# Splitting the third group's w1 rows into three bfloat16 parts as well

### What is the reference?

```python
def cond(inputs, initial_state):          # per batch row, along the sequence
    rates = relu(inputs) * 0.001
    c = initial_state[:, None, :] + cumsum(rates, axis=1)
    fl = floor(c)
    prev = concatenate([floor(initial_state)[:, None, :], fl[:, :-1, :]], axis=1)
    return (fl - prev) / 0.001            # few entries are not zero

def ffn(x, router_w, w1, w2):             # E = 8 experts, K = 2, capacity C, FFN 1024, H 256
    probs = softmax(x_flat @ router_w.T)
    top_v, top_i = top_k(probs, K); top_v = top_v / sum(top_v)
    for k in range(K):
        ...
        h = gelu(einsum('ech,ehf->ecf', expert_in, w1), approximate=False)
        y = einsum('ecf,efh->ech', h, w2)
        out = out + tok * (gate * keep)[:, None]

x = x + ffn(cond(x, cond_1024), router_w, w1, w2)    # x is 32 x 64 x 256 float32
```

### What was edited?

Group 2's rows are split as group 3's are, and its product is the sum of three bfloat16 products. Both splits are done in two halves of 512 columns, each with its own semaphore step. The storage of the three parts of group 2 is the place of group 0's used rows and the half of `floors` that is no longer read. On VectorE `rest_parts(2)` and `low_parts(2)` stand ahead of the chain of the pairs. On ScalarE the order of the copies around gelu changes: group 2's high and middle parts come ahead of `gelu(1)`, group 3's high parts behind `gelu(1)`, its middle parts behind `gelu(2)`.

```diff
--- before.py
+++ after.py
@@ -172,7 +172,7 @@
         ev_info = sb("ev_info", [P, ST, E, MI], BF16)
         ev_lane = sb("ev_lane", [P, ST, E, EVENTS], BF16)
         spare_theta = spare_sb[:, :, :].rearrange("p j c -> p (j c)")
-        ev_pair = sb("ev_pair", [P, D - 1, PAIRS])
+        ev_pair = sb("ev_pair", [P, D - 2, PAIRS])
         pair_map = sb("pair_map", [P, ST, E, HALF], BF16)
         w1_index = sb("w1_index", [P, D], I32)
         w1_got = sb("w1_got", [P, D, FFN])
@@ -182,7 +182,11 @@
             "p (d f n) -> p d f n", d=2, f=FC)
         x_whole = rate[:, 1, :, :]
         w1_parts = sb("w1_parts", [P, 3, FFN], BF16)
-        ev_pair_b = sb("ev_pair_b", [P, PAIRS], BF16)
+        ev_pair_b = sb("ev_pair_b", [P, 2, PAIRS], BF16)
+        used_rows = w1_got[:, 0, :].bitcast(BF16)
+        w1_split = {D - 2: [used_rows[:, 0:FFN], used_rows[:, FFN:2 * FFN],
+                            floors[:, 2:RING, :, :].rearrange("p r a c -> p (r a c)")],
+                    D - 1: [w1_parts[:, q, :] for q in range(3)]}
         w1_rest = rate[:, 2:RING, :, :].rearrange("p r a c -> p (r a c)")
         y = rate[:, 0, :, :]
         y_hi = sb("y_hi", [PAIRS, 2, H], F32R)
@@ -721,20 +725,24 @@
                 i = f - (FIRST_PARTS[n - 1] + 1 if n else 0)
                 return bank[2 + n][:, i * PAIRS:(i + 1) * PAIRS]
 
-            def last_hidden():
-
-                d = D - 1
-                pe.wait_ge(map_out, D)
-                pe.wait_ge(w1_hi_set, 1)
-                pe.wait_ge(w1_mid_set, 1)
-                pe.wait_ge(w1_lo_set, 1)
+            def split_hidden(d):
+
+                pe.wait_ge(map_out, d + 1)
                 for half in range(2):
-                    pe.wait_ge(h_done, 2 * (d - 3) + half + 1)
+                    n = 2 * (d - D + 2) + half + 1
+                    pe.wait_ge(w1_hi_set, n)
+                    pe.wait_ge(w1_mid_set, n)
+                    pe.wait_ge(w1_lo_set, n)
+                    if d == 2:
+                        pe.wait_ge(h_first_done, len(FIRST_PARTS))
+                    else:
+                        pe.wait_ge(h_done, 2 * (d - 3) + half + 1)
                     for i in range(CH):
                         f = half * CH + i
                         for q in range(3):
                             mm = nc.tensor.matmul(HID[d % 2][half][:, i * PAIRS:(i + 1) * PAIRS],
-                                                  w1_parts[:, q, f * P:(f + 1) * P], ev_pair_b[:, :], start=(q == 0), stop=(q == 2))
+                                                  w1_split[d][q][:, f * P:(f + 1) * P], ev_pair_b[:, d - D + 2, :],
+                                                  start=(q == 0), stop=(q == 2))
                     mm.then_inc(h_ready, 1)
 
             def hidden(d):
@@ -796,10 +804,10 @@
             project(0)
             take_pairs()
             hidden(1)
-            hidden(2)
+            split_hidden(2)
             project(1)
             combine(0)
-            last_hidden()
+            split_hidden(3)
             project(2)
             combine(1)
             project(3)
@@ -961,17 +969,32 @@
                 nc.scalar.activation(x_over[:, :, :].rearrange("p j c -> p (j c)"), x_sb[:, :, :].rearrange("p j c -> p (j c)"),
                                      ACT.Relu, bias=x_bound[:, 0:1], accum_out=faults[:, 0:1]).then_inc(x_seen, 1)
 
+            HF = FFN // 2
+
+            def high_parts(d):
+                act.wait_ge(w1_in[d], 16)
+                for half in range(2):
+                    at = slice(half * HF, (half + 1) * HF)
+                    nc.scalar.copy(w1_split[d][0][:, at], w1_got[:, d, at]).then_inc(w1_hi_set, 1)
+
+            def middle_parts(d):
+                for half in range(2):
+                    at = slice(half * HF, (half + 1) * HF)
+                    act.wait_ge(w1_rest_set, 2 * (d - D + 2) + half + 1)
+                    nc.scalar.copy(w1_split[d][1][:, at], w1_rest[:, at]).then_inc(w1_mid_set, 1)
+
             first_gelu()
-            act.wait_ge(w1_in[D - 1], 16)
-            nc.scalar.copy(w1_parts[:, 0, :], w1_got[:, D - 1, :]).then_inc(w1_hi_set, 1)
-            for d in range(1, D):
-                gelu(d)
-                if d == 1:
-                    act.wait_ge(w1_rest_set, 1)
-                    nc.scalar.copy(w1_parts[:, 1, :], w1_rest).then_inc(w1_mid_set, 1)
-                round_y(d - 1)
-                if d == 2:
-                    check_x()
+            high_parts(2)
+            middle_parts(2)
+            gelu(1)
+            high_parts(3)
+            round_y(0)
+            gelu(2)
+            middle_parts(3)
+            round_y(1)
+            check_x()
+            gelu(3)
+            round_y(2)
 
             act.wait_ge(verdict_set, 1)
             with act.If(act.value_load(verdict[0:1, 0:1]) != P * NV):
@@ -1123,7 +1146,7 @@
                 v.tensor_scalar(w1_index[:, d:d + 1], MAP[d][:, 0:1], MAP[d][:, 1:2], 2 * d * H - 1 + FAR, ALU.add, ALU.add).then_inc(indexed, 1)
 
             def pair_events(d):
-                v.tensor_scalar(ev_pair[:, d, :] if d < D - 1 else ev_pair_b[:, :], slot_off[:, 0:PAIRS], MAP[d][:, 2:3], None,
+                v.tensor_scalar(ev_pair[:, d, :] if d < D - 2 else ev_pair_b[:, d - D + 2, :], slot_off[:, 0:PAIRS], MAP[d][:, 2:3], None,
                                 ALU.is_equal).then_inc(map_out, 1)
 
             def take_y(d):
@@ -1186,19 +1209,35 @@
                                           None, ALU.is_equal)
                 ins.then_inc(pairs_mapped, 1)
 
+            HF = FFN // 2
+
+            def rest_parts(d):
+                if d > D - 2:
+                    dve.wait_ge(w1_lo_set, 2)
+                for half in range(2):
+                    at = slice(half * HF, (half + 1) * HF)
+                    dve.wait_ge(w1_hi_set, 2 * (d - D + 2) + half + 1)
+                    v.tensor_tensor(w1_rest[:, at], w1_got[:, d, at], w1_split[d][0][:, at], ALU.subtract).then_inc(w1_rest_set, 1)
+
+            def low_parts(d):
+                for half in range(2):
+                    at = slice(half * HF, (half + 1) * HF)
+                    dve.wait_ge(w1_rest_set, 2 * (d - D + 2) + half + 1)
+                    dve.wait_ge(w1_mid_set, 2 * (d - D + 2) + half + 1)
+                    v.tensor_tensor(w1_split[d][2][:, at], w1_rest[:, at], w1_split[d][1][:, at], ALU.subtract).then_inc(w1_lo_set, 1)
+
+            rest_parts(2)
+            low_parts(2)
             dve.wait_ge(pair_mm, 1)
             link(v.tensor_copy(pairs[:, :, :], pair_ps))
             link(v.tensor_tensor(pair_a[:, :], pairs[:, :, 0], pairs[:, :, 1], ALU.add))
             link(v.tensor_tensor(pair_gate[:, :], pair_a[:, :], pairs[:, :, 2], ALU.add))
             take_y(0)
-            dve.wait_ge(w1_hi_set, 1)
-            v.tensor_tensor(w1_rest, w1_got[:, D - 1, :], w1_parts[:, 0, :], ALU.subtract).then_inc(w1_rest_set, 1)
+            rest_parts(3)
+            rest_y(0)
             for d in range(D):
                 v.tensor_scalar(to_out[:, d, :], slot1[:, :], pairs[:, d, 3:4], None, ALU.is_equal).then_inc(paired, 1)
-            dve.wait_ge(w1_rest_set, 1)
-            dve.wait_ge(w1_mid_set, 1)
-            v.tensor_tensor(w1_parts[:, 2, :], w1_rest, w1_parts[:, 1, :], ALU.subtract).then_inc(w1_lo_set, 1)
-            rest_y(0)
+            low_parts(3)
 
             C = 1
             link(v.tensor_scalar(in_range[:, :], cond3[:, :], 0.0, None, ALU.is_ge))
```

### Where does the old version spend its time?

The page is one execution under the profiler, slowest core; times in us unless marked ns, Lnnn a source line. Parts: engine busy times, 40 slices in busy tenths (PEclk is TensorE's granted clock), DMA queues, the critical chain, the costliest instruction groups (busy, mean ns, idle before and its releaser), DMA issues.

```text
span 59.6 us, 1213 instructions
## 1 busy us (share of the span) xinstructions
PE 51.2 (86%) x399; PEld 30.9 (52%) x399; DVE 36.1 (61%) x146; ACT 29.9 (50%) x51; POOL 21.9 (37%) x66
## 2 busy tenths in 40 slices
PE   2999999999998799989899999999999999991000
PEld 1324365675442535434786699865876576560000
DVE  3399789994779756999897069798410061134000
ACT  0496999862577787190080078940299940000000
POOL 5799999397030710447777000000000000002720
PEclk9999999999999999999999999999999999999965
DMA  0499999999999999524789508989999999100220
GB/s 0 103 319 291 338 310 305 381 362 349 348 335 349 349 347 348 177 46 165 168 330 322 192 21 256 380 248 386 355 347 374 382 378 356 67 0 0 85 70 11
DMA packets 13545, 14.82 MB, mean 249 GB/s; under 512 B 648, under 2 KB 13040, under 8 KB 13536
## 3 DMA queue, kind: packets, MB, share of 16 engines
q1 hardware_dynamic: 12608, 12.62, 65.3%
q0 software_dynamic: 816, 2.01, 10.6%
q10 hardware_dynamic: 112, 0.07, 0.7%
HBM read 13.08 MB, written 2.36 MB: 259 GB/s over the span
## 4 chain that ended last, share of the span: by engine, by line
PE 67%; DMA 12%; DVE 6%; issue 5%; POOL 3%; ACTq 1%; POOLq 0%; DVEq 0%
PE bank L772 24%; PE bank L752 10%; PE bank L562 8%; DMA w_got<-in_L_ffn_w_dram,w_index 7%; DMA router_rows<-in_L_ffn_router_w_dram 5%; POOL out_dram L552 3%; PE bank L583 3%; PE bank L593 3%; PE bank L590 3%; PE bank L736 2%; PE bank L602 2%; PE bank L788 2%; ACTq L859 1%; PE bank L573 1%; DVE floors L1043 1%
## 5 line engine op out<-in xcount | busy, mean ns | idle before, releaser
L562 PE MATMUL bank<-ones_b 128*128 128x512 bf16 x49 | 14.6, 429 | 1.1 <-POOL ones_b L438 1.1
L772 PE MATMUL bank<-w_sb,spare_sb 128*64 128x256 f32 x128 | 14.7, 382 | 0.0
L772 PEld LDWEIGHTS bank<-w_sb,spare_sb 128*64 128x64 f32 x128 | 8.8, 137 | 4.5
L552 POOL DMA_INDIRECT out_dram<-floors,out_index x2 | 2.0, 1015 | 22.1 <-DVE floors L1234 21.8
L562 PEld LDWEIGHTS bank<-ones_b 128*128 128x128 bf16 x49 | 4.3, 105 | 5.4 <-issue 2.1
L1134 DVE TENSOR_SCALAR rate<-bank,pair_gate 128x256 f32<-128x256 f32 x4 | 1.9, 484 | 7.3 <-PE bank L772 7.2
L752 PE MATMUL bank<-ev_pair,w_got 128*128 128x128 f32 x48 | 5.9, 279 | 0.2 <-DMA w_got<-in_L_ffn_w_dram,w_index 0.2
L533 POOL DMA_INDIRECT w_got<-in_L_ffn_w_dram,w_index x4 | 4.1, 1022 | 5.1 <-ACT w_got L863 3.6
L752 PEld LDWEIGHTS bank<-ev_pair,w_got 128*128 128x128 f32 x48 | 5.5, 192 | 0.7 <-DMA w_got<-in_L_ffn_w_dram,w_index 0.6
L1034 DVE SCALAR_TENSOR_TENSOR x_lo<-x_sb,x_hi 128x512 fp32r<-128x512 f32 x7 | 4.9, 726 | 0.5 <-ACT x_hi L874 0.5
L874 ACT ACTIVATE x_hi<-x_sb 128x512 fp32r<-128x512 f32 x7 | 4.2, 628 | 0.5 <-DMA x_sb<-in_x_dram 0.5
(11 more groups left out here) (229 smaller groups left out, 88.9 us busy)
## 6 DMA issues: line engine op xcount, KB each, us to landing
w_sb<-in_L_ffn_w_dram SPq DMA_DIRECT2D x8, 1024.0 KB, 10.8
x_sb<-in_x_dram SPq DMA_DIRECT2D x8, 256.0 KB, 4.8
out_dram<-x_sb SPq DMA_DIRECT2D x1, 2048.0 KB, 14.8
cond<-in_cond_dram ACTq DMA_DIRECT2D x2, 32.0 KB, 2.1
w_got<-in_L_ffn_w_dram,w_index POOLq DMA_INDIRECT x4, 4.8
cond<-in_cond_dram SPq DMA_DIRECT2D x1, 32.0 KB, 1.9
x_rows<-in_x_dram,out_index POOLq DMA_INDIRECT x2, 4.1
out_dram<-floors,out_index POOLq DMA_INDIRECT x2, 2.9
```

The lines of the kernel that those rows point to most:

```text
L552: g.indirect_dma_start(out=out_rows[:, :], out_offset=bass.IndirectOffsetOnAxis(ap=out_index[:, t:t + 1], axis=0), in_=ffn_out[:, t, :], i ...
L562: nc.tensor.matmul(bank[2][:, 0:4 * P], ones_b[:, :], ones_b[:, :].unsqueeze(1).to_broadcast([P, 4, P]), start=True, stop=True)
L772: mm = nc.tensor.matmul(Y[d % 2][at, :], hT[:, d % 2, f, at], w2_sb[:, 2 * d + side, f, :], start=(f == 0), stop=(f == FC - 1))
```

### What were the times without the change?

| | before |
|---|---|
| median of 3 runs | 61.28 us (61.23 to 62.52) |
| the profiled execution's own time | 61.33 us |
| its span in the trace | 59.6 us |
| TensorE (PE) busy | 51.2 us, 86% |
| VectorE (DVE) busy | 36.1 us, 61% |
| ScalarE (ACT) busy | 29.9 us, 50% |
| GpSimd (POOL) busy | 21.9 us, 37% |
| granted TensorE clock, mean | 0.979 |
| chain that ended last | PE 67%, DMA 12%, DVE 6%, issue 5% |

### What was predicted before the run?

TensorE was taken to set the end as long as the other engines stay ahead. Its 0.5 us gain is swallowed, about 0.7 us of slack is spent, and the end moves 1.0 us later: 62.3 us, range 61.1 to 62.8.

### What happened to the run time?

Run time went up by 0.59%.

| | before | after |
|---|---|---|
| median, 42 runs each | 61.30 us (60.64 to 62.52) | 61.69 us (61.10 to 62.71) |
| ratio, 95% interval | | 1.0059 (1.0039 to 1.0080) |
| profiled execution: its own time, span | 61.33, 59.6 us | 61.62, 59.9 us |
| PE busy / DVE busy / ACT busy | 51.2 / 36.1 / 29.9 us | 50.4 / 38.3 / 32.1 us |

Ratios are formed from undisturbed runs alone, medians from all, so the two need not agree in the last digit. The forecast was 62.3 us, 1.0 us of loss. The measured loss is 0.36 us (61.30 times 0.0059; 0.24 to 0.49 by the interval). TensorE lost 0.8 us of work, VectorE and ScalarE got 2.2 us more each, and the kernel became slower.

What follows compares the result with a forecast made beforehand.

Steps and rivals of the forecast that it cites:

- The gain on TensorE: Third group's product in bfloat16: 1.36 us instead of 1.89, giving back 0.5 us, with parts ready at 36.1, before 36.5.
- VectorE's start of the chain of the pairs: On VectorE, after the third group's parts: the chain starts at about 36.1 and not 34.64, 1.5 us later.
- VectorE's second scaling: Second scaling of y on VectorE, which began at 42.02 us before, begins at about 43.7.
- From the scaling to the last gelu: On ScalarE, rounding and the 3.71 us check wait for the scaling; last gelu begins at about 48.5, not 46.85.
- The slack: Spare time before TensorE's last project, about 0.7 us, which the delay would spend.
- the stall: TensorE would reach the last project at 47.7 us and wait for gelu until about 49.2.
- The end: After the last project, the kernel's end moves by the same 1.0 us, to 62.3 us.
- The other side: VectorE catches up (rows landing earlier, halves overlapping), the check stays off the path, and 0.5 us remain: 60.8 us.

### Why the prediction had the cause right and the size wrong

**The cause.** The changed kernel is slower because making the third group's parts delays VectorE's second scaling of y (`take_y(1)`), that delays ScalarE's pass over x (`check_x`), and the last group's gelu stands behind that pass. TensorE then stalls 1.05 us before the last project (`project(3)`): its row shows 0.97 us of idle time, ended by ScalarE's gelu. It had gained 0.46 us until there: 1.05 - 0.46 = 0.59 us of loss in the trace. With the pass over x moved into ScalarE's idle time, and the split kept, the stall is gone and the kernel takes 60.37 us, ratio 0.989 (0.980 to 0.998) to the kernel before; the same move in the kernel before gives 1.001 (0.996 to 1.007). With the small checks of VectorE moved behind the second scaling, the ratio is 0.987 (0.978 to 0.996).

**The step that failed.** The forecast had gelu of the last group 1.65 us later; in the trace it was 1.11 us later. That term was 0.54 us too large, and the slack in front of the last project, taken as about 0.7 us, was 0.52. The way of the delay was right at each turn. This brings the forecast loss of 1.0 us down to the trace's 0.59 us; the measured times say 0.36 us, and the rest of the miss stays open.

**The gain on TensorE (said: 0.5 us, parts ready at 36.1, before 36.5).** Right. Measured 0.46 us: the second and third group's products took 3.77 us together before, and 1.98 + 1.34 = 3.32 us after. VectorE's last record of the parts ends at 34.55 + 1.29 = 35.84 us, the first weight load from them begins at 36.00, and the third group's product followed the second's without a gap. With the product put back to float32 the time stayed at 61.69 us: the gain was there on TensorE and was swallowed, as said. In that run's trace the wait for gelu was 0.52 us and not 0.97.

**VectorE's start of the chain of the pairs, the copy of `pairs` and what follows it (said: 1.5 us later).** Right. Counted from the first product of gathered rows, the copy that opens it comes 5.93 us after it before and 7.36 us after, 1.43 us later. One subtraction of 512 columns takes 0.684 to 0.694 us and two of them 1.29 us together, where the whole of 1,024 took 1.21 and 1.23 us: halving costs 0.06 to 0.08 us. The Trainium skill, "VectorE: DVE Perf Modes", section "The TRN2 errata — SBUF-src ops pay a fixed extra latency per instruction", gives (N + 151) / 0.96 ns for a float32 addition of two tensors. Taken over to these subtractions it is an estimate of 691 ns for 512 columns and 1,224 for 1,024; the trace agrees with both. By that rule alone two halves would be 1.38 us, an estimate too; the measured 1.29 us decides, and it leaves 0.60 us from one start to the next, less than the length of one.

**VectorE's second scaling (said: at 43.7, 1.7 us later).** Too late by 0.3 us. It came 1.41 us later, counted in the same way (13.31 us after the first product before, 14.72 after). The wait for the last group's high part was 0.67 us (said: 0.5), but the 0.33 and 0.40 us for which VectorE used to stand idle in this stretch vanished, and from the last group's first subtraction to the scaling it took 5.60 us, where the same work took 5.63 us before without its idle time. The forecast's own terms (36.1, 1.0 us to the end of the first scaling as before, 0.5 of wait, 5.6 to 5.8 of work) add up to 43.2 to 43.4 and not to 43.7: about 0.3 us of it had no row.

**From the scaling to the last gelu (said: as long as before, gelu at 48.5 us).** This is the second part that was mis-sized. Before, the rounding began at 42.54 us:

```profile
42.54 0.41 ACT L956 CAST y_hi<-rate 128x256 fp32r<-128x256 f32 x1 [3.10 <-DVE rate L1134]
```

The pass over x began 0.60 us after it, 0.20 us of it shown as issue; in the changed kernel the pass began 0.32 us after the rounding, although the instructions are the same. With 0.3 us from this and 0.3 us from the scaling, gelu began 1.11 us later than before and not 1.65 us (19.25 us against 18.14 us after the first product).

**The slack (said: about 0.7 us) and the stall (said: 1.5 us).** The project began 0.83 us after gelu in the changed kernel. Before, gelu at 46.85 would have let it begin at 47.68, and it began at 48.20: the slack was 0.52 us, smaller than said. (Gelu's first half takes 0.60 us, and TensorE began 0.23 us after its end, where the forecast had 0.1.) The stall was 1.05 us, of which TensorE's gain of 0.46 us is taken off.

**The end (said: +1.0 us, 62.3 us).** The trace has +0.59 us and the 42 runs of each kernel +0.36 us (0.24 to 0.49). The last 0.2 us between the two are not explained. The three variants of the changed kernel lean the same way: their times lie 0.1 to 0.4 us below what their distance from the first product gives. The first gathered product begins at 28.71 and 28.43 us in the two kernels without the split, and at 28.40, 28.14, 28.69 and 28.20 us in the four with it. The means differ by 0.2 us, but single traces of the same kind differ by up to 0.55 us, so this proves nothing.

**The other side (said: VectorE catches up, the 0.5 us remain, 60.8 us).** It did not happen in the changed kernel. With the small checks moved, VectorE's second scaling came 12.92 us after the first product (13.31 before), and the kernel took 60.64 us; with the pass moved, VectorE stayed as late as in the changed kernel (14.72 us), and the gain remained as well, at 60.37 us.

The Trainium skill, "Trainium Architecture — The Big Picture", section "What this means for kernel authors", says that a matmul does not hold up a copy on VectorE unless a semaphore stands between them. The trace agrees: from 41 to 44 us of the changed kernel TensorE was busy 3.00 us and VectorE 2.46 us. It also shows what the semaphores do where they stand: three engines in a row, each running its own program in order, carry VectorE's delay into TensorE (0.97 us of wait, ended by ScalarE).

### What carries over to other kernels?

When work is taken from the engine that sets the end and given to one that has idle time, follow the receiving engine's program to the next thing that others wait for, and add up what stands behind it there: here 2.27 us of idle time on VectorE were no room for 2.6 us of subtractions, because a 3.7 us pass on ScalarE hung on what came later in VectorE's program. Long work that nobody waits for (a check over all inputs) belongs where its engine would stand idle before a wait, not behind the wait: moved there, it turned a change from 0.6% slower to 1.1% faster (0.2 to 2.0%), while the same move in the kernel before, where the last gelu was ready in time anyway, was worth nothing (ratio 1.001). A term by which the two kernels differ is best read as a distance from a common event, since here 0.3 us of difference between the two traces stood already before the first product of gathered rows.

### What did the runs show of the hardware that was not expected?

- ScalarE began the pass over x 0.60 us after it began the rounding of y in the kernel before, but 0.31 to 0.32 us after it in the changed kernel, in the one with VectorE's checks moved back and in the one with the third group's product in float32. The program says the same in all four there. What took the 0.28 us (the profile calls 0.20 of it issue) stays open, and it rests on one trace of the kernel before.
- TensorE stood still 0.97 us and the granted clock did not fall: the changed kernel's own windows around the stall, with the columns window, length, then busy time and instructions of PE, PEld, DVE, ACT and POOL, granted clock, DMA share and GB/s:

```profile
44.00:47.00 3.00, 3.00 (x30) 1.82 (x27) 0.48 (x2) 3.00 (x2) 0.00 (x0) 1.00 1.09 377
47.00:48.40 1.40, 0.51 (x4) 0.30 (x3) 0.43 (x1) 1.40 (x4) 0.00 (x0) 1.00 1.08 380
48.40:52.00 3.60, 3.52 (x32) 2.65 (x32) 0.71 (x3) 0.60 (x2) 0.00 (x0) 1.00 0.51 182
```

TensorE is busy 0.51 of 1.40 us in the middle row, and the clock is 1.00 (2.4 GHz) in all three: the stall cost its own length and nothing more (the last project took 3.67 us before and after).
